# Two counts of a threshold search placed behind up products, and a gelu table loaded in another stage

**Profiler page.** How to read it: one execution, slowest core, us unless ns; L and a number is a source line. 1 busy time by engine, 2 the same in 40 slices (tenths; PEclk the granted TensorE clock), 3 DMA queues, 4 the chain that set the end, 5 groups by cost and what they waited for, 6 DMA issues and landing times.

```text
span 883.5 us, 15042 instructions
## 1 busy us (share of the span) xinstructions
PE 808.8 (92%) x4837; PEld 699.2 (79%) x4837; DVE 722.6 (82%) x1634; ACT 610.9 (69%) x1240; POOL 340.3 (39%) x460
## 2 busy tenths in 40 slices
PE   6999999999999998503699999999999999999996
PEld 5878888888888886402499889988998889889996
DVE  5589999999999999878898888989889889446441
ACT  2589989989998998330766747758577585674772
POOL 5234666555556655510203323133042430433421
PEclk9999999999999999855798989999899899998999
DMA  8311222222222211100404104042041230411110
GB/s 190 119 36 33 58 64 59 64 63 58 56 57 56 57 41 50 48 24 4 147 1 150 43 23 153 26 131 68 8 156 37 87 112 1 156 43 37 50 42 24
DMA packets 33807, 58.11 MB, mean 66 GB/s; under 512 B 5614, under 2 KB 25538, under 8 KB 33730
## 3 DMA queue, kind: packets, MB, share of 16 engines
q0 software_dynamic: 9216, 28.06, 11.7%
q1 hardware_dynamic: 23554, 28.47, 10.1%
q10 hardware_dynamic: 960, 0.63, 0.2%
HBM read 40.23 MB, written 16.91 MB: 65 GB/s over the span
## 4 chain that ended last, share of the span: by engine, by line
PE 50%; DVE 4%; issue 2%; DMA 1%; POOL 1%; ACT 1%; POOLq 0%; ACTq 0%; DVEq 0%
PE bank L1579 21%; PE bank L1596 20%; PE bank L1546 5%; PE bank L1412 1%; DMA hrow<-h_rows,lists 1%; PE bank L1594 1%; DVE above L1103 1%; DVE cnt L1107 1%; PE bank L1471 1%; PE bank L1530 0%; DVE cand L1099 0%; POOL out_rows L498 0%; PE bank L1456 0%; DVE flag L1126 0%; DVE thr L1132 0%
## 5 line engine op out<-in xcount | busy, mean ns | idle before, releaser
L491 POOL DMA_INDIRECT hrow<-h_rows,lists x64 | 67.0, 1047 | 250.1 <-DVE lists L1207 230.6
L734 ACT ACTIVATE hf<-bank,b1s 128x512 f32<-128x512 f32 x128 | 87.5, 684 | 88.2 <-PE bank L1579 52.2
L1596 PE MATMUL bank<-w2hi,hhi 128*128 128x256 f32 x512 | 148.4, 290 | 0.0
L1596 PE MATMUL bank<-w2lo,hhi 128*128 128x256 f32 x512 | 144.6, 282 | 0.0
L1596 PE MATMUL bank<-w2hi,hlo 128*128 128x256 f32 x512 | 144.5, 282 | 0.0
L1244 DVE TENSOR_TENSOR hlo<-hf,hhi 128x512 fp32r<-128x512 f32 x128 | 87.4, 686 | 44.0 <-ACT hhi L741 43.4
L498 POOL DMA_INDIRECT out_rows<-xhat,lists x64 | 66.0, 1031 | 118.4 <-DVE xhat L1252 101.6
L1406 PE MATMUL bank<-proj,eT 128*128 128x265 f32 (+1 forms) x384 | 99.3, 395 | 1.4 <-DVE r L971 1.4
L1596 PEld LDWEIGHTS bank<-w2hi,hhi 128*128 128x128 f32 x512 | 97.5, 191 | 1.7
L1596 PEld LDWEIGHTS bank<-w2lo,hhi 128*128 128x128 f32 x512 | 97.7, 191 | 1.3
L1596 PEld LDWEIGHTS bank<-w2hi,hlo 128*128 128x128 f32 x512 | 97.4, 190 | 0.0
(11 more groups left out here) (209 smaller groups left out, 1984.6 us busy)
## 6 DMA issues: line engine op xcount, KB each, us to landing
h_rows<-hrow SPq DMA_DIRECT2D x16, 520.0 KB, 3.4
w1s<-in_w SPq DMA_DIRECT2D x8, 1024.0 KB, 5.7
w2s<-in_w SPq DMA_DIRECT2D x8, 1024.0 KB, 9.3
erow<-in_table,row_of POOLq DMA_INDIRECT x64, 3.7
b2s<-in_b SPq DMA_DIRECT2D x8, 128.0 KB, 3.5
hrow<-h_rows,lists POOLq DMA_INDIRECT x64, 2.8
out_rows<-xhat,lists POOLq DMA_INDIRECT x64, 2.5
work<-in_proj ACTq DMA_DIRECT2D x1, 340.0 KB, 4.0
```

Source lines behind the costliest of these rows:

```text
L491: pl.indirect_dma_start(grow[:, kb, s, :], None, h1_rows, which).then_inc(g_rows[kb][s], 16)
L734: ac.activation(hf[:, f % 2, :], banks[f % 2][:, :], ACT.Gelu_apprx_tanh, bias=b1s[:, e % 2, f:f + 1]).then_inc(S.gelu_done, 1)
L1596: x = mm(banks[2 + s][:, 0:D], h[:, f, a], w[:, f, :], start=False, stop=(f == FC - 1 and n == 2))
```

**Starting point.**

| quantity | value |
|---|---|
| median of 3 runs | 885.95 us (885.25 to 886.09) |
| the profiled execution | 885.21 us, span 883.5 us |
| PE busy | 808.8 us (92%) |
| DVE busy | 722.6 us (82%) |
| ACT busy | 610.9 us (69%) |
| granted PE clock, mean | 0.94 |

**Computes.**

```python
def balanced_assignment(scores):            # T = 8192, E = 8, C = 1024
    taken = jnp.zeros((T,), dtype=bool)
    parts = []
    for e in range(E):
        s = jnp.where(taken, -jnp.inf, scores[:, e])
        _, idx = jax.lax.top_k(s, C)
        parts.append(idx)
        taken = taken.at[idx].set(True)
    return jnp.concatenate(parts)
...
routed = feat[sort_by_expert].reshape(E, C, D)         # D = 256, F = 1024
h = layer_norm(routed, ln_g, ln_b)
h = jax.nn.gelu(jnp.einsum('ecd,edf->ecf', h, w1) + b1[:, None, :])
h = jnp.einsum('ecf,efd->ecd', h, w2) + b2[:, None, :]
out = routed + h
```

**Modification.** On PE, count 4 of search 1 moves from the end of the list's turn `x = -1` to behind the second up product of the first expert's first half, and count 5 from behind the first up product to behind the third. On DVE, the second nlo part of that half is made ahead of digit 4 in place of behind it. On ACT, the table that holds gelu is loaded behind the copy into `place_of`, which runs during the first search.

```diff
@@ ACT @@
             ac.activation(place_of[:, :, :], iota_i[:, :].unsqueeze(2).broadcast_to([P, P, NT]), ACT.Copy
                           ).then_inc(S.place_of_ready, 1)
+            ac.preload_act_table_set("gelu_apprx_tanh_and_others")
@@ DVE @@
                 each(low_nbT, x + 1, 0, 0)
+                if x == -1:
+                    low_nbT(0, 0, 1)
                 each(take_digit, x + 2, 4)
-                each(low_nbT, x + 1, 0, 1)
+                each(low_nbT, x + 1 if x != -1 else -1, 0, 1)
                 each(count_above, x + 2, 5)
@@ PE @@
             for x in range(-2, E):
                 each(up, x, 0, 0)
-                each(count_round, x + 1, 5)
+                each(count_round, x + 1 if x else -1, 5)
                 each(up, x, 0, 1)
+                if x == 0:
+                    count_round(1, 4)
                 each(up, x, 0, 2)
+                if x == 0:
+                    count_round(1, 5)
                 each(up, x, 0, 3)
                 each(count_round, x + 1, 6)
                 each(down, x, 0, 0)
...
                 each(down, x, 1, 5)
-                each(count_round, x + 2, 4)
+                each(count_round, x + 2 if x != -1 else -1, 4)
                 each(down, x, 1, 6)
```

**Outcome.** About level: a run takes 0.31% more time than it did.

The changed kernel takes 887.63 us (median of 12, 886.53 to 890.04) against 885.42 us before (12 runs on the same chips, 884.21 to 886.11). The ratio is 1.0031, with a 95% interval of 1.0022 to 1.0041: slower by about 2.7 us by the ratio, 2.2 us by the medians. The profiled execution of the changed kernel took 887.24 us, with a span of 885.5 us.

A forecast was written before the change was run, and what follows sets the result against it. The prediction took DVE's later first hlo to hold the first down product, near 438.5 instead of 437.3 us, with PE full afterwards. The 1.5 us gained was lost in waits, summing to +1.1 to +1.2 us: 887.1 us, range 885.0 to 888.9.

The forecast's parts named there:

- the sum: Whole kernel: the delay at the first down product adds +1.1 to +1.2 us, more if the clock rises late.
- The largest chance, 0.57: Whole kernel: time within 0.2% of before, chance 0.57, against 0.13 for faster and 0.30 for slower.
- DVE would stand idle until count 4 had run behind the second up product: First expert's first half: DVE idle from 430.4 to near 432.8 us; hlo near 437.6 to 437.9 instead of 435.02.
- 4.7 us of DVE work between count 4 and the first hlo: DVE's queue: digit 4, count 5, a w2lo, digit 5 and count 6 precede the first hlo, 4.7 us.
- The first up product would end about 1.2 us earlier: PE, first expert's first half: both nlo parts made back to back, product ends near 431.1 us, some 1.2 us earlier.
- Count 4 would run near 432.8 us: PE's queue: count 4 runs behind the second up product, near 432.8 us, ending DVE's idle time from 430.4.
- more if the clock rises late: PE at the up products: loss exceeds +1.1 to +1.2 us if the clock rises late and the second stays slow.
- The strongest way to the other side: PE's earlier start raises the clock sooner, DVE's slack absorbs the delay, 1.5 us remains: 884.4 us; faster had chance 0.13.
- The third up product would get about 1.5 us ahead: PE: third up product about 1.5 us ahead, table load having held it about half a microsecond; lost waiting for counts 5, 6.
- PE is full from there on, so the delay stays: After the first down product starts, PE is full (12.00 of 12 us), so the delay is not made up.

**Why the prediction was right, and where its size was off.**

The change makes the kernel 0.31% slower (887.63 against 885.42 us). The main cause: two counts of the second search (a count is a matmul of 0.2 us, and DVE takes the next digit of the threshold from it) now stand behind up products in PE's queue, PE works these off at the lower clock, and DVE waits 3.91 us for the first count with the first hlo, which the first down product needs, still behind it in its own queue. With the two counts put back on PE, and all else of the change kept, the kernel took 884.64 us, ratio 0.9993 to the kernel before.

- *The forecast was 887.1 us, 885.0 to 888.9, with 0.30 for slower by over 0.2%.* The direction and the mechanism were right, the size was half of what came: the sum had 1.15 us, measured were 2.2 us by the medians and 2.7 by the ratio. That the forecast time lies only 0.5 us from the measured one is in part luck: it was counted from 885.95 us, the median of three runs of the kernel before, and the twelve of the comparison had 885.42. The largest chance, 0.57, had gone to a change within 0.2%, which did not come.
- *DVE would stand idle until count 4 had run behind the second up product, and the first hlo and down product would come late.* Right. The idle time is 3.91 us. With each count one up product earlier it was 1.35 us, and the time fell to 885.59 us, ratio 1.0006.
- *4.7 us of DVE work between count 4 and the first hlo, in unchanged order.* Right: from 433.38 to 438.08 us, 4.70 us.
- *The first up product would end about 1.2 us earlier.* Too much by half a microsecond. Before, PE was done with it 5.70 us after nhi (432.26 us, where it stops to wait for count 5); after, the next product starts at 4.99 us (430.55), 0.7 us earlier. Two readings were wrong. The forecast had PE wait for the second nlo part before the change; it did not, its matmuls on nlo began at 431.20 us with no idle time ahead of them. And after the change I let the last two matmuls start with one nlo part each; the code waits for both parts before either, and PE stood idle for 1.05 us until 429.52 us.
- *Count 4 would run near 432.8 us; "more if the clock rises late".* This is the mis-sized term. On the time scale of the trace before it ran at 434.1 us (433.11, and 1.0 us for the earlier nhi), 1.3 us later. Of these, 0.45 us come from the later end of the first up product (431.55 in place of 431.1). The larger part, 0.86 us, comes from the second: it took three times 0.85 us, 2.56 us in all, at the lower clock, where the forecast had 1.7 us and so the higher clock for most of it. Sum: 1.15 + 1.3 = 2.45 us, where the trace shows 2.49 us at the first down product.
- *The strongest way to the other side: PE's earlier start raises the clock sooner and DVE's slack takes up the delay, 884.4 us.* The opposite came. Before, the first up product starts at 429.36 us, PE goes on nearly without a break, and by 433.2 us a pair of matmuls takes 0.63 us. After, it starts at 426.33 us, and on that trace's own scale pairs still take 1.05 us at 432.25 us; the first at 0.63 us is that of 435.04 us. The granted clock of 424 to 434 us fell from 0.56 to 0.50. With extra matmuls that kept PE busy ahead of the up products it was 0.83, DVE's wait 2.23 us, and the time 885.30 us. The Trainium skill, in TensorE: Matmul & The Clock Gate, section "What's actually happening", says that the gate sets the clock by how busy PE has been recently. The trace agrees so far: PE's earlier start had a pause of 1.05 us in it and brought no earlier rise.
- *The third up product would get about 1.5 us ahead, half a microsecond of it from the table load, and lose that in waits for counts 5 and 6.* The slow product before it left 0.2 us (434.2 against 434.38). The table load alone, moved in the kernel before, was worth 0.1% (884.56 us, ratio 0.999, interval 0.9982 to 0.9999) and 0.35 us in the trace. In the changed order the load would have been hidden: the first gelu is done by 431.54 us and DVE comes to its hlo at 438.08. That is argued from the trace; the changed order with the load left in its old place was not run. The Trainium skill, in ScalarE: Activation LUTs, section "What ACT_TABLE_LOAD costs", gives 1283 ns for a load, and about 2.66 us with a drain. The trace has 1.28 us for the load, and gelu starts right behind it (433.64 us), so no run here shows the rest.
- *PE is full from there on, so the delay stays.* Right. The last down product starts 3.0 us later after than before, counted from nhi; where the half microsecond beyond 2.49 us comes from was not looked into.

**What to carry to other kernels.**

A small step of one engine's chain (a count of 0.2 us) that is moved behind large work of another engine waits for all of that work, and so does everything behind it in the first engine's queue. Before such a move, follow the waiting engine's queue to the next thing that the busy engine needs; here it was the first hlo, five steps on. And price the work that the small step now waits for at the clock that the rows around it show, here the lower one: an earlier start of PE brought no earlier rise of its clock.

**What the runs showed of the hardware.**

Without the extra matmuls, no earlier start of PE brought an earlier rise of its clock. With the first up product begun at 428.98 us and no pause in it, the higher clock was there at 432.2 us (the changed kernel with both counts put back). With it begun at 426.3 to 427.0 us and a pause of 1.0 us before its last two matmuls, the higher clock came at 435.0 to 435.8 us, in three kernels of three: the changed one, that with count 4 one up product earlier, and that with both counts one up product earlier. That the pause is the cause is not shown. In the changed kernel PE went on without a break from 429.52 us, only 0.5 us after the start of the kernel with the counts put back, and its clock rose 2.9 us later; no run took the pause away and left the rest.

The clock also fell where it had been high: in the kernel before with extra matmuls, after an idle time of 2.24 us, pairs of up matmuls went from 0.69 us back to 1.2 us while PE was at work on them, and the profiled execution of that kernel took 886.81 us, 2 us over its own median.
